# Folding the first norm into a selective-scan stage, splitting its B rows into three bfloat16 parts, and moving its products

### Which function is being tuned?

```python
x = x + _L0_attn_a_ref(_layernorm(x, axis=-1), ...)
# inside, b = 8, l = 256, d_in = 256, n = 16, dt_rank = 64
xr = x @ W_in
xs, res = (xr[..., :d_in], xr[..., d_in:])
xc = depthwise_causal_conv(xs, conv_w, taps=4) + conv_b
u = silu(xc)
x_dbl = u @ W_x
delta = softplus(x_dbl[..., :dt_rank] @ W_dt + b_dt)
Bm = x_dbl[..., dt_rank:dt_rank + n]
Cm = x_dbl[..., dt_rank + n:]
deltaA = exp(delta[..., None] * A)
deltaB_u = delta[..., None] * Bm[:, :, None, :] * u[..., None]
hs = scan(deltaA, deltaB_u)        # h[t] = deltaA[t] * h[t-1] + deltaB_u[t]
y = einsum('bldn,bln->bld', hs, Cm) + u * D
y = y * silu(res)
return y @ W_out
```

### Which lines change?

The stage of the first norm goes. Inside the state space DVE measures and scales group by group, POOL takes the powers, PE turns each group and ACT copies it. The first convolution starts after the first group, and the other groups are turned between the first quarter's products.

The rows of B (and C) are written by ACT as a bfloat16 part; PE subtracts that part from the bank with a matmul of minus ones, ACT writes the rest as a second part, and so a third. The picking matmul reads the three parts in bfloat16 (96 rows) where it read 32 rows of float32. ACT makes three more copies in each quarter, PE two more small products.

The places n of the products move: the output product of the last quarter from 3 to 14, its addition to x and the statistics from 4 to 15, the gating from after unit 1 to after unit 2, and the skip products from 2 to 3; x_dbl comes one place earlier and z and gate products one later. In the first quarter DVE computes relu instead of ACT.

```diff
-def layernorm(nc, m, name, transposed=True):
...
 def state_space(nc, m):
...
     B_ROW, DECAYS, ACCUMULATED, FREE = 0, 1, 5, 7
-    CONVOLVED_AT, OUT_AT, XD_AT, Z_AT, RES_AT = (0, 2), 3, 5, (7, 8), (10, 12)
-    U_AT, CROW_AT, ABS_AT, LN_AT, GATE_AT = (2, 4), 7, (9, 10), 12, (13, 15)
-    Y_AT, X_AT, DELTA_AT, DU_AT, POWER_AT = 1, 4, 12, 12, 5
+    TURNED_IN = (FREE, DECAYS, DECAYS + 1, B_ROW)
+    CONVOLVED_AT, XD_AT, REST_AT, Z_AT, RES_AT, OUT_AT = (0, 2), 4, (6, 7), (8, 9), (11, 13), 14
+    U_AT, PART_AT, ABS_AT, EXP_AT, LN_AT, GATE_AT = (2, 4), (6, 7, 8), (9, 10), 11, 12, (13, 15)
+    Y_AT, STATES_AT, X_AT, DELTA_AT, DU_AT, POWER_AT = 2, 3, 15, 12, 12, 1
     with ExitStack() as own:
...
         d_diag = sb("d_diag", [P, CH, P])
-        pick = sb("pick_rows", [96, NST, P])
+        pick = sb("pick_rows", [96, NST, P], BF16)
+        minus = sb("minus_part", [2 * 32, 96], BF16)
         u = sb("u", [P, 2, CH, BANK])
...
         xd = sb("x_dbc", [96, 2, BANK])
+        bc3 = sb("bc_split", [96, 2, BANK], BF16)
         delta = sb("delta", [P, 2, CH, BANK])
...
         hs = sb("h_state", [P, SLOTS, CH * BANK])
...
...
             def _(pool):
+                for g in range(GROUPS):
+                    group_power(nc, pool, m, g, s["ss_in_stats"], s["ss_in_power"])
                 nc.gpsimd.memset(pick[:], 0.0).then_inc(s["ss_pool"], 1)
-                pool.wait_ge(s["ss_pool"], 1)
-                nc.gpsimd.affine_select(out=pick[:], in_=pick[:], compare_op=ALU.not_equal, fill=1.0, base=-DTR,
-                                        pattern=[[-1, NST], [0, P]], channel_multiplier=1).then_inc(s["ss_pool"], 1)
+                for part in range(3):
+                    pool.wait_ge(s["ss_pool"], part + 1)
+                    nc.gpsimd.affine_select(out=pick[:], in_=pick[:], compare_op=ALU.not_equal, fill=1.0,
+                                            base=-32 * part, pattern=[[-1, NST], [0, P]],
+                                            channel_multiplier=1).then_inc(s["ss_pool"], 1)
...
                         spread_b(unit + LEAD)
-                    if n == POWER_AT and q:
-                        group_power(nc, pool, m, q - 1, s["ss_stats"], s["ss_power"])
+                    if n == POWER_AT and q > 1:
+                        group_power(nc, pool, m, q - 2, s["ss_stats"], s["ss_power"])
+                group_power(nc, pool, m, QUARTERS - 2, s["ss_stats"], s["ss_power"])
...
             def _(dve):
+                def normed(g):
+                    dve.wait_ge(s["ss_in_power"], g + 1)
+                    normed_group(nc, dve, m, g, s["ss_in_power"], s["ss_in_norm"])
...
+                group_stats(nc, dve, m, m.x, 0, s["ss_in_stats"])
                 for k in range(CONV):
...
                 ins.then_inc(s["ss_tap"], 1)
+                normed(0)
+                for g in range(1, GROUPS):
+                    group_stats(nc, dve, m, m.x, g, s["ss_in_stats"])
+                    if g > 1:
+                        normed(g - 1)
+                normed(GROUPS - 1)
                 for c in range(CH):
...
                 ins.then_inc(s["ss_diag"], 1)
+                nc.vector.memset(minus[:], 0.0).then_inc(s["ss_minus"], 1)
+                dve.wait_ge(s["ss_minus"], 1)
+                for part in range(2):
+                    rows = slice(32 * part, 32 * part + 32)
+                    nc.vector.tensor_scalar(minus[rows, DTR:96], m.ident[rows, rows], -1.0, None, ALU.mult)\
+                        .then_inc(s["ss_minus"], 1)
...
                 zeros(1)
-                dve.wait_ge(s["ss_abs"], 2 * CH)
+                for c in range(CH):
+                    dve.wait_ge(s["ss_z"], c + 1)
+                    dve.wait_ge(s["ss_abs"], c + 1)
+                    nc.vector.tensor_scalar(t_relu[:, c, :], ps[:, DECAYS + c, :], w.dt_b[:, c:c + 1], 0.0, ALU.add,
+                                            ALU.max).then_inc(s["ss_relu0"], 1)
+                dve.wait_ge(s["ss_relu0"], CH)
                 zeros(0)
...
                 dve.wait_ge(s["ss_delta"], 1)
+                dve.wait_ge(s["ss_turned"], GROUPS)
                 nc.vector.tensor_tensor(du[:, 0], delta[:, 0], u[:, 0], ALU.mult).then_inc(s["ss_du"], 1)
...
             def _(pe):
+                def turn(g):
+                    turn_group(nc, pe, m, g, TURNED_IN[g], s["ss_in_norm"], s["ss_turned"])
...
                 def conv(q, c, bank):
+                    pe.wait_ge(s["ss_xt"], q + 1)
                     for k in range(CONV):
...
+                def rest_of_b(q, part):
+                    pe.wait_ge(s["ss_part"], 3 * q + part + 1)
+                    rows = slice(32 * part, 32 * part + 32)
+                    nc.tensor.matmul(ps[0:96, FREE, :], minus[rows, :], bc3[rows, q % 2, :], start=False, stop=True,
+                                     skip_group_check=True).then_inc(s["ss_rest"], 1)
...
                 def z_product(q, c, bank):
...
                     q, n = divmod(unit, NST)
-                    pe.wait_ge(s["ss_crow"], q + 1)
-                    nc.tensor.matmul(ps[:, B_ROW, :], pick[DTR:96, n, :], xd[DTR:96, q % 2, :], start=True, stop=True)\
+                    pe.wait_ge(s["ss_part"], 3 * (q + 1))
+                    nc.tensor.matmul(ps[:, B_ROW, :], pick[:, n, :], bc3[:, q % 2, :], start=True, stop=True)\
                         .then_inc(s["ss_pick"], 1)
...
                         pe.wait_ge(s["ss_gate"], CH * q)
+                        pe.wait_ge(s["ss_part"], 3 * q)
+                        if q > 2:
+                            pe.wait_ge(s["ss_x"], q - 2)
                         conv(q, 0, FREE)
...
                     if n == XD_AT:
-                        if q > 1:
-                            pe.wait_ge(s["ss_x"], q - 1)
                         xd_product(q)
+                    for part in range(2):
+                        if n == REST_AT[part]:
+                            pe.wait_ge(s["ss_crow"], q + 1)
+                            rest_of_b(q, part)
                     if n == Z_AT[0]:
-                        pe.wait_ge(s["ss_crow"], q + 1)
+                        pe.wait_ge(s["ss_part"], 3 * (q + 1))
                         z_product(q, 0, FREE)
                     if n == Z_AT[1]:
-                        pe.wait_ge(s["ss_abs"], 2 * CH * q + 2)
+                        pe.wait_ge(s["ss_abs"], CH * (2 * q - 1) + 2)
                         z_product(q, 1, FREE)
                     if n == RES_AT[0]:
-                        pe.wait_ge(s["ss_abs"], 2 * CH * (q + 1))
+                        pe.wait_ge(s["ss_abs"], CH * (2 * q + 1))
                         res_product(q, 0, FREE)
...
+                turn(0)
                 pe.wait_ge(s["ss_tap"], 1)
-                for c in range(CH):
-                    conv(0, c, ACCUMULATED + c)
+                conv(0, 0, ACCUMULATED)
+                turn(1)
+                turn(2)
+                conv(0, 1, ACCUMULATED + 1)
+                turn(3)
                 for c in range(CH):
...
                 pe.wait_ge(s["ss_crow"], 1)
+                pe.wait_ge(s["ss_xt"], GROUPS)
                 for c in range(CH):
                     z_product(0, c, DECAYS + c)
-                pe.wait_ge(s["ss_pool"], 2)
-                pick_row(0)
                 pe.wait_ge(s["ss_diag"], 1)
                 skip_products(0)
+                pe.wait_ge(s["ss_minus"], 3)
+                for part in range(2):
+                    rest_of_b(0, part)
+                pe.wait_ge(s["ss_pool"], 4)
+                pick_row(0)
                 for unit in range(QUARTERS * NST + LAG):
...
                     if 0 < q < QUARTERS and n == OUT_AT:
-                        pe.wait_ge(s["ss_u"], CH * min(q + 2, QUARTERS))
+                        pe.wait_ge(s["ss_gate"], CH * min(q + 2, QUARTERS))
                         out_product(q - 1)
-                    if 0 < q < QUARTERS and n == LAG:
+                    if 0 < q < QUARTERS and n == STATES_AT:
                         pe.wait_ge(s["ss_y"], q)
                         skip_products(q)
-                    if unit >= LAG:
+                        for late in range(unit - STATES_AT, unit - LAG):
+                            add_state(late)
+                    if unit >= LAG and not (0 < q < QUARTERS and LAG <= n < STATES_AT):
                         add_state(unit - LAG)
+                pe.wait_ge(s["ss_x"], QUARTERS - 1)
                 out_product(QUARTERS - 1)
...
+                def part_of_b(q, part):
+                    if part:
+                        act.wait_ge(s["ss_rest"], 2 * q + part)
+                    nc.scalar.activation(bc3[32 * part:32 * part + 32, q % 2, :], ps[DTR:96, FREE, :], ACT.Copy)\
+                        .then_inc(s["ss_part"], 1)
...
                 def gates(q, c, bank):
...
                         .then_inc(s["ss_abs"], 1)
-                    nc.scalar.activation(t_relu[:, c, :], ps[:, bank, :], ACT.Relu, bias=w.dt_b[:, c:c + 1])\
```

(31 more changed lines are left out.)

### Where does the old version spend its time?

The page is one execution under the profiler, slowest core; times in us unless marked ns, Lnnn a source line. Parts: engine busy times, 40 slices in busy tenths (PEclk is TensorE's granted clock), DMA queues, the critical chain, the costliest instruction groups (busy, mean ns, idle before and its releaser), DMA issues. The chain is left out here.

```text
span 1235.9 us, 17863 instructions
## 1 busy us (share of the span) xinstructions
PE 959.2 (78%) x6026; PEld 574.7 (47%) x6026; DVE 745.9 (60%) x1611; ACT 518.8 (42%) x1012; POOL 528.4 (43%) x421
## 2 busy tenths in 40 slices
PE   2798989887987496588887875973498889694993
PEld 1233333332456154355454454951365565363881
DVE  3388888897243615677775665436456663676334
ACT  3567575732212231155565860222044445573120
POOL 2189787986123405644302033756313200202672
PEclk9899989899999698699998997995679999898897
DMA  5422222200900001623312001121723320001122
GB/s 221 181 88 94 88 94 71 102 8 0 272 1 2 0 1 47 171 66 93 103 41 111 27 13 46 52 61 36 183 56 76 99 72 3 0 2 34 44 50 75
DMA packets 69952, 86.02 MB, mean 70 GB/s; under 512 B 5696, under 2 KB 57896, under 8 KB 67176
## 3 DMA queue, kind: packets, MB, share of 16 engines
q1 hardware_dynamic: 66920, 78.84, 21.7%
q0 software_dynamic: 2944, 6.04, 1.9%
HBM read 65.30 MB, written 19.14 MB: 68 GB/s over the span
## 5 line engine op out<-in xcount | busy, mean ns | idle before, releaser
L1384 DVE TENSOR_REDUCE at_max<-psum 128x4 f32<-128x1024 f32 (+1 forms) x128 | 147.1, 1162 | 107.8 <-PE psum L1197 107.5
L1489 ACT ACTIVATE at_e<-psum 128x1024 f32<-128x1024 f32 (+1 forms) x128 | 122.8, 960 | 114.8 <-PE psum L1224 114.2
L494 POOL TENSOR_TENSOR h_state<-h_state,c_rows 128x1024 f32<-128x1024 f32 x64 | 153.0, 2402 | 35.5 <-DVE h_state L553 30.5
L553 DVE TENSOR_TENSOR_SCAN h_state<-psum,h_state 128x1024 f32<-128x1024 f32 x64 | 145.0, 2284 | 2.5 <-ACT psum L715 1.1
L288 POOL TENSOR_TENSOR ln_rstd<-ln_var_eps,minus_half 128x4 f32<-128x4 f32 x37 | 38.9, 1052 | 251.2 <-DVE ln_var_eps L281 251.2
L602 PE MATMUL psum<-h_state,ident 128*128 128x512 f32 x256 | 129.1, 635 | 1.6 <-POOL h_state L494 1.6
L715 ACT ACTIVATE psum<-delta,pack_early 128x510 f32<-128x510 f32 x128 | 82.9, 680 | 89.8 <-DVE h_state L553 89.6
L1224 PE MATMUL psum<-at_q_stack,at_k_stack 128*128 128x256 bf16 (+1 forms) x512 | 82.1, 273 | 9.9 <-DVE at_max L1384 7.0
L1197 PE MATMUL psum<-at_k_stack,at_q_stack 96*128 96x256 bf16 (+1 forms) x512 | 86.1, 288 | 4.5 <-DMA at_k_stack<-at_k_parts 4.5
L602 PEld LDWEIGHTS psum<-h_state,ident 128*128 128x128 f32 x256 | 47.4, 197 | 75.6 <-issue 63.3
L2137 ACT ACTIVATE ex_h_t<-psum 128x512 f32<-128x512 f32 x46 | 27.5, 597 | 125.7 <-PE psum L2054 125.7
(11 more groups left out here) (308 smaller groups left out, 2031.4 us busy)
## 6 DMA issues: line engine op xcount, KB each, us to landing
c_rows<-bc_rows_scratch SPq DMA_DIRECT2D x32, 512.0 KB, 4.2
at_k_parts<-at_qk_parts SPq DMA_DIRECT2D x48, 192.0 KB, 6.8
at_q_stack<-at_q_parts SPq DMA_DIRECT2D x48, 192.0 KB
at_k_stack<-at_k_parts SPq DMA_DIRECT2D x16, 576.0 KB
toeplitz<-kernel_scratch SPq DMA_DIRECT2D x8, 1024.0 KB, 10.7
b_rows<-bc_rows_scratch SPq DMA_DIRECT2D x20, 256.0 KB, 5.5
e_w<-in_m_w_dram SPq DMA_DIRECT2D x2, 2048.0 KB, 10.1
at_q_parts<-at_qk_parts SPq DMA_DIRECT2D x16, 192.0 KB, 4.1
```

The costliest lines, as they stand in the source:

```text
L494: nc.gpsimd.tensor_tensor(h, h, cs[:, n:n + 1, :].to_broadcast([P, CH, BANK]), ALU.mult)\
L553: nc.vector.tensor_tensor_scan(h, decay_banks(unit).rearrange("p c t -> p (c t)"), h, 0.0, ALU.mult, ALU.add).then_inc(s["ss_h"], 1)
L1384: nc.vector.tensor_reduce(mx[:, i, GS * j:GS * j + GS], slot_heads(("sq", s, i))[:, :, 0:key_end[i]], AX.X, ALU.max).then_inc(k["mx"], 1)
L1489: nc.scalar.activation(e[:, s % 2, i, :, lo:], slot_heads(unit)[:, :, lo:], ACT.Exp, scale=SCALE).then_inc(k["ex"], 1)
```

### How long did it take before?

| what | value |
|---|---|
| time, median of 3 (lowest to highest) | 1239.44 us (1238.28 to 1241.55) |
| profiled execution, its time | 1237.25 us |
| profiled execution, its span | 1235.9 us |
| PE busy | 959.2 us (78%) |
| PE weight load (PEld) busy | 574.7 us (47%) |
| DVE busy | 745.9 us (60%) |
| ACT busy | 518.8 us (42%) |
| POOL busy | 528.4 us (43%) |

### What happened to the run time?

New time over old: 0.9762, so faster.

The changed kernel takes 1209.73 us (median of 4, 1206.05 to 1211.79), the kernel before, with one more run, 1238.86 us. The ratio is 0.9762 (95% interval 0.9729 to 0.9796), about 29 us less. The profiled execution took 1206.05 us, its span is 1204.7 us.

What follows compares the result with a forecast made beforehand. It took a serial chain to bound the head and DVE, with POOL close behind and held up by PE, the quarters; 6 (head) + 15 (waits) + 1 (tail) = 22 us off 1239.4 gave about 1217 us, range 1209 to 1228.

Steps and rivals of the forecast that it cites:

- The head: Before the first B product: first convolution near 21.6 instead of 29.41, 8 us less turns and copies, 6 us saved.
- The picks' TensorE time: In the quarters: 49.5 us of PE picks fall to about 15, some 8 us a quarter, against under 1 for subtracting products.
- The waits that go: In the quarters: lighter PE and later gating remove 15 of DVE's 21.7 us of waits, 12.4 for picks, 9.3 before gating.
- The third of the waits that was to stay: In the quarters: what remains of DVE's 21.7 us of waits for picks and additions after the 15 us counted as removed.
- The tail: Before the last gating: third residual and statistics, about 3 us of DVE, move into 4.50 idle; POOL binds, 1 us counted.
- The slower case: In the quarters: output product at n = 14 stops PE, picks stall; 27 us lost, about 1244 us; slower given 0.04.

### Why was the prediction right, and where it was too small?

The forecast was 1217 us in a range of 1209 to 1228; the time is 1209.7 us, at its lower edge. The main cause is the picking matmul in bfloat16: it frees TensorE's in-order queue, which held back VectorE, the engine that bounds the quarters. With the picks put back to float32 and everything else changed, 20.5 of the 23.8 us won between the first B product and the next stage came back, the whole time rose by 20.6 us by the ratio to the kernel before (0.9928 against 0.9762), and VectorE's idle time in the stretch went from 6.7 back to 26.5 us. It had been 31.7 in the kernel before, and is 12.2 with bfloat16 picks and the old places: the short picks take 19.5 to 19.8 us of idle time away, the new places 5.2 to 5.5, whichever comes first. That the time fell in the range is the mechanism's doing; that it fell 7 us below the forecast is one term, the waits, and to a lesser part the head.

- **The head, 6 us foreseen, 8.0 measured.** The start of the first convolution was foreseen at 21.6 and was 21.75 us. What was wrong is the time given back: the three other turns and copies and the part copies were to cost some 2 us. From the first convolution to the first B product it is 46.54 - 21.75 = 24.8 us, against 54.51 - 29.41 = 25.1 before: nothing is given back. The added work is there, but other work shrank as much. The turns stand among the convolutions (a float32 matmul leaves two records each), whose sixteen records take 10.11 us before and 5.32 + 3.60 now: the weights come 0.85 us apart for the first records and 0.43 after, up to 34.70 us before (5.3 us from the start) and up to 24.44 now (2.7 us), although the profile gives a granted clock of 1.00 over both; why is not shown. From the copy of x_dbl to the sum for delta it is 8.7 us against 9.0: one of the three part copies lies in the way now (0.6 us), and the two relus that went to DVE had kept ACT 0.9 us longer there. That the two balance was not foreseen and is luck. With only the norm's stage put back the first B product came 7.3 us later, so the gain is the fold's.

- **The picks' TensorE time, about 8 us a quarter foreseen: right in kind and nearly in size.** The queue time is read from the starts. One float32 pick keeps PE's queue for 1.05 us and one bfloat16 pick for 0.22, as the start of what follows shows, first in the kernel before, then in the changed one:

```profile
271.06 1.12 PE L596 MATMUL psum<-x_dbc,pick_rows 32*128 32x512 f32 x2
272.11 3.70 PE L602 MATMUL psum<-h_state,ident 128*128 128x512 f32 x8
```

```profile
106.26 0.38 PE L592 MATMUL psum<-bc_split,pick_rows 96*128 96x512 bf16 x1
106.48 1.88 PE L598 MATMUL psum<-h_state,ident 128*128 128x512 f32 x4
```

 So 44 picks give back 44 x 0.83 = 36.5 us, 9 a quarter, and PE's busy time in the whole stretch fell by 38.1 us. The two small products that take the parts off cost 2.5 us in three quarters, 0.8 a quarter, as foreseen. That a pick shrank to about a fifth fits the Trainium skill, FP8 and Floating Point Precision, section TensorE Precision Notes, by which true FP32 takes four passes through the array. The trace agrees: four float32 products of 512 columns back to back keep the changed kernel's PE from 101.11 to 104.55 us, 0.86 each or about four times 0.22; a single float32 pick takes 0.19 more.

- **The waits that go, the step that was mis-sized.** I took 15 of 21.7 us of DVE's waits for PE, 12.4 for picks and 9.3 before the gatings. Nearly all went: the first fell to 1.8 and the second to nothing, 19.9 of the 21.7. With the issue gaps, which the sum left out, the wait before the B products fell from 15.1 to 2.4 us, and 22.0 us went together. The third of the waits that was to stay had no reason in a row, and it did not stay: DVE is now busy 56.98 of 58 us. With the gating put back to its old place and the light PE kept, 3.7 us of waiting came back, so 5.6 of the 9.3 are the lighter PE's too.

- **The tail, 1 us foreseen.** POOL was to bind and leave 1 of 3 us. It did not: the third residual and its statistics filled the wait before the last gating, 4.50 us before and 1.98 now, 2.5 us. But the same move put the statistics of the second residual beside POOL, and there a variance line of 0.16 us took 2.38 us in the changed kernel's profile (210.87 us, far from the tail), which gives most of that back. With output product and residual at their old places as well as the gating, the last gating waited 4.49 us again and no variance line was held; the stretch was as long as with the old gating alone (234.0 us both): these two moves gained nothing that the profiles show.

- **The slower case did not come.** It had the output product at place 14, waiting for the next quarter's gates, stop PE and then DVE, and the part copies stall the picks, 9 us a quarter. In the changed kernel PE waited 1.1 us in all for those gates, DVE 1.8 us in all for picks, and DVE did not wait at the residual inside the quarters: the product ended at 206.20 + 2.05 = 208.25 us, the residual began at 208.44 right behind its scan.

The account: 8.0 in the head and 25.0 of DVE's idle time, less 1.2 of longer DVE work, make 31.8 us at the start of the next stage (306.33 to 274.54); the profiles' spans differ by 31.2 and the medians by 29.1 us. The forecast's 6 + 15 + 1 stand against 8.0 in the head and, of the 25.0, 22.0 in the waits, 2.5 before the last gating and 0.5 elsewhere.

### What carries over to other kernels?

When a busy in-order engine feeds a chain (PE was busy 98% of 58 us in the quarters before, 92% of the whole stretch), its queue time is paid by the chain even where each of its products looks short. In the changed kernel 88 extra bfloat16 passes of 0.21 us, 17.0 to 18.5 us of PE's busy time, cost DVE the same idle time ahead of the additions of the states (7.1 us) as inside the picks (6.9 us). A float32 matmul that only copies rows with a one-hot matrix can be had as bfloat16 parts stacked along the contraction, one pass of 0.22 us instead of 1.05, for three small copies and two small products a quarter. When a bound is lifted, count the whole wait until the next engine's busy time is reached, here DVE's 215 us of 222, and take the moves of products as a small extra: they took 5.5 us of DVE's idle time with the light PE and 5.2 with the heavy one, and shortened the stretch by 6.0 and 3.3 us.

### What did the runs show of the hardware?

Short DVE instructions on data in SBUF can take as long as the POOL instruction beside them. The timeline of the changed kernel at the end of a quarter:

```profile
210.87 2.38 DVE L281 TENSOR_SCALAR ln_var_eps<-ln_mean_var 128x4 f32<-128x4 f32 x1
210.88 2.36 POOL L456 TENSOR_TENSOR h_state<-h_state,c_rows 128x1024 f32<-128x1024 f32 x1
```

The variance line takes 0.16 us elsewhere; here it ended with POOL's 2.36 us. The sum for delta took 1.23 us in the head, 2.66 inside the quarters of the kernel before and 2.8 to 3.0 in those of the changed one. It can be held by two POOL instructions in a row, as with the gating alone at its old place:

```profile
88.73 4.65 POOL L456 TENSOR_TENSOR h_state<-h_state,c_rows 128x1024 f32<-128x1024 f32 x2
...
89.14 5.33 DVE L500 TENSOR_TENSOR delta<-t_relu,t_abs 128x1024 f32<-128x1024 f32 x1
```

In the changed kernel the two POOL instructions there took 5.64 us and the sum 3.02: it got in between them. No run here shows what decides between the two. While POOL selected the picking matrix (28.23 to 34.58 us), DVE's two d_diag products took 2.21 us, against 0.56 before. The Trainium skill, SBUF — State Buffer, section SBUF: two separate sides, states that the port pair which DVE and GpSimd share is an exclusive lock, held for the whole instruction; the trace agrees. Over the kernels with bfloat16 picks DVE's busy time from the first B product to the last gating went from 215.3 to 221.9 us, most of it such instructions, depending on how the two engines stood to each other, which no run here held apart from the edits.
